# A mixture-of-experts tail with half tiles: rows stand still and 256 weight columns stream, on one core

**Profile.** One profiled execution on the slowest core, in us unless ns is written; L12 is line 12 of the kernel. 1 busy time (PEld: TensorE's weight loads), 2 busy tenths in 40 slices (PEclk: granted clock), 3 DMA queues, 4 the chain that ended last, 5 costly groups with the idle time before them and its releaser, 6 DMA issues.

```text
span 540.7 us, 11863 instructions
## 1 busy us (share of the span) xinstructions
PE 498.2 (92%) x3802; PEld 456.5 (84%) x3802; DVE 382.5 (71%) x847; ACT 311.9 (58%) x734; POOL 382.5 (71%) x343
## 2 busy tenths in 40 slices
PE   6988999979969998999989879999999999999992
PEld 5646787757757898999988879999999999999992
DVE  1489788997996378867688888766665666565661
ACT  1225456536525375686564556676777767776661
POOL 1426666368667288899777879987778777887981
PEclk8999999998987999999999999999999999999997
DMA  8999882001102300221301211221121112111101
GB/s 264 349 392 411 349 322 86 19 21 56 45 21 75 104 16 28 33 50 42 60 12 30 57 36 42 51 40 32 32 39 19 30 30 30 21 23 29 13 11 19
DMA packets 32123, 45.16 MB, mean 84 GB/s; under 512 B 9693, under 2 KB 28253, under 8 KB 31837
## 3 DMA queue, kind: packets, MB, share of 16 engines
q1 hardware_dynamic: 24535, 34.66, 18.7%
q0 software_dynamic: 6576, 8.92, 9.6%
q10 hardware_dynamic: 960, 0.94, 0.6%
HBM read 33.50 MB, written 21.82 MB: 102 GB/s over the span
## 4 chain that ended last, share of the span: by engine, by line
PE 45%; DVE 11%; POOL 3%; issue 2%; ACT 2%; DVEq 1%; ACTq 0%; POOLq 0%
PE ps_gu L1658 30%; PE ps_y L1675 13%; DVE w_lo L1527 2%; POOL w_lo L1464 2%; DVE ps_gu L1532 1%; DVE hid_lo L1536 1%; PE ps_x L1645 1%; ACT hid_hi L1411 1%; DVE y_out L1555 1%; DVEq L1324 1%; POOL out_x L1473 1%; DVE total L408 1%; PE ps_y L649 1%; ACT w_hi L1390 1%; DVE step_two L573 0%
## 5 line engine op out<-in xcount | busy, mean ns | idle before, releaser
L1464 POOL TENSOR_TENSOR w_lo<-w,w_hi 128x512 fp32r<-128x512 f32 x152 | 212.2, 1443 | 61.0 <-ACT w_hi L1390 60.2
L1658 PE MATMUL ps_gu<-xt_hi,w_hi 128*128 128x256 f32 (+1 forms) x608 | 172.5, 284 | 1.7 <-POOL w_lo L1464 1.5
L1658 PE MATMUL ps_gu<-xt_lo,w_hi 128*128 128x256 f32 (+1 forms) x608 | 170.5, 280 | 0.0
L1658 PE MATMUL ps_gu<-xt_hi,w_lo 128*128 128x256 f32 (+1 forms) x608 | 170.4, 280 | 0.0
L1658 PEld LDWEIGHTS ps_gu<-xt_hi,w_hi 128*128 128x128 f32 x608 | 114.8, 189 | 3.3 <-POOL w_lo L1464 2.9
L1658 PEld LDWEIGHTS ps_gu<-xt_hi,w_lo 128*128 128x128 f32 x608 | 114.8, 189 | 0.0
L1658 PEld LDWEIGHTS ps_gu<-xt_lo,w_hi 128*128 128x128 f32 x608 | 114.6, 189 | 0.0
L1532 DVE TENSOR_TENSOR ps_gu<-act_g,ps_gu 128x256 f32<-128x256 f32 (+1 forms) x152 | 61.5, 405 | 54.2 <-ACT act_g L1404 49.9
L1390 ACT CAST w_hi<-w 128x512 fp32r x152 | 94.0, 619 | 8.3 <-issue 8.2
L1404 ACT ACTIVATE act_g<-ps_gu 128x256 f32<-128x256 f32 (+1 forms) x152 | 56.1, 369 | 71.7 <-PE ps_gu L1658 70.3
L1675 PE MATMUL ps_y<-w_hi,hid_hi 128*128 128x256 f32 x280 | 81.5, 291 | 9.7 <-DVE hid_lo L1536 9.7
(11 more groups left out here) (197 smaller groups left out, 767.5 us busy)
## 6 DMA issues: line engine op xcount, KB each, us to landing
grouped<-in_pad SPq DMA_DIRECT2D x1, 10296.0 KB
w<-in_L_ffn_w SPq DMA_DIRECT2D x8, 1024.0 KB, 13.1
w2s<-in_L_ffn_w SPq DMA_DIRECT2D x4, 1024.0 KB, 13.8
xg<-grouped SPq DMA_DIRECT2D x16, 256.0 KB, 2.7
out_x<-xall SPq DMA_DIRECT2D x8, 256.0 KB
xall<-in_x SPq DMA_DIRECT2D x1, 1024.0 KB, 12.4
xall<-in_x SPq DMA_DIRECT2D x1, 768.0 KB, 10.4
ctxT<-in_ctx_t SPq DMA_DIRECT2D x1, 616.0 KB, 6.2
```

The costliest lines, as they stand in the source:

```text
L1464: pool.tensor_tensor(w_lo[:, f % NB], unit_weights(e, f), w_hi[:, f % NB].bitcast(F32), ALU.subtract).then_inc(w_lo_done, 1)
L1658: mm = pe.matmul(ps_gu[f % NB][:, m, 0:n], lhs, rhs[:, a, c, 0:n], start=(k == 0), stop=(k % (3 * DC) == 3 * DC - 1), skip_group_check=True)
```

**Old kernel.**

| what | value |
| --- | --- |
| median of 3 runs | 542.57 us (541.62 to 542.62) |
| the profiled execution's own time | 542.53 us |
| its span in the profile | 540.7 us |
| PE (TensorE) busy | 498.2 us, 92% of the span |
| PEld (weight load) busy | 456.5 us, 84% |
| DVE (VectorE) busy | 382.5 us, 71% |
| ACT (ScalarE) busy | 311.9 us, 58% |
| POOL (GpSimd) busy | 382.5 us, 71% |
| chain that ended last: PE, DVE, POOL | 45%, 11%, 3% of the span |
| mean granted TensorE clock | 0.972 of full speed |

**Task.**

```python
x = x + tanh(g_xattn[0]) * xattn(layernorm(x), ctx_1024, ...)      # 8 x 256 tokens of 256
# then, on T = 2048 tokens, E = 4 experts, each token goes to its 2 best:
h = silu(einsum('td,edf->etf', xf, w1)) * einsum('td,edf->etf', xf, w3)   # d = 256, f = 1024
expert_out = einsum('etf,efd->etd', h, w2)
out = einsum('te,etd->td', gates, expert_out)
x = x + tanh(g_ffn[0]) * out
```

**Modification.** For the three slots of 128 rows alone, a function `short` replaces `slot` on TensorE, ScalarE and VectorE. In `up` the slot's rows (`xt_hi`, `xt_lo`) are the stationary operand, and gate and up weights stream together, 256 columns: 6 matmuls in place of 12. The hidden block then has the rows on the partitions, so VectorE writes silu(gate) * up into `act_g` in SBUF, and TensorE transposes it (`turn_hidden`) into the PSUM bank of the unit, behind `up` of the next unit. ScalarE's high part and VectorE's low part read that bank, one unit later than before. VectorE copies the high part of every second pair of w2; ScalarE keeps the others. GpSimd's work is as before.

```diff
@@ -1311,6 +1311,7 @@
         w_hi_done, w_lo_done, w2_hi_done, w2_lo_done = sem("w_hi_done"), sem("w_lo_done"), sem("w2_hi_done"), sem("w2_lo_done")
         up_done, silu_done, hid_done, hid_hi_done, hid_lo_done = sem("up_done"), sem("silu_done"), sem("hid_done"), sem("hid_hi_done"), sem("hid_lo_done")
         down_done, y_scaled = sem("down_done"), sem("y_scaled")
+        hid_turned, w2_copied = sem("hid_turned"), sem("w2_copied")
         added = [sem(f"added{i}") for i in range(2)]
 
 
@@ -1323,14 +1324,19 @@
             at = slot_expert[0:1, s:s + 1] if isinstance(s, int) else slot_expert[0:1, bass.ds(s, 1)]
             return eng.value_load(at, min_val=0, max_val=E - 1)
 
-        def run_slots(slot):
+
+        def short_unit(s, f):
+            return FC * (s - FULLS) + f
+
+        def run_slots(slot, short):
             for s in range(UNROLLED):
                 slot(s, s % 2)
             with slot.engine.Fori(0, PAIRS) as j:
                 for i in range(2):
                     slot(2 * j + UNROLLED + i, (UNROLLED + i) % 2)
-            for s in range(FULLS - 1, SLOTS):
-                slot(s, s % 2)
+            slot(FULLS - 1, (FULLS - 1) % 2)
+            for s in range(FULLS, SLOTS):
+                short(s, s % 2)
 
         def tiles_of(s):
             return 1 if isinstance(s, int) and s >= FULLS else TH
@@ -1438,6 +1444,36 @@
                         if isinstance(s, int):
                             routing(u)
 
+                def short_hidden_hi(s, f):
+                    act.wait_ge(hid_turned, short_unit(s, f) + 1)
+                    act.wait_ge(down_done, FC * s + f - NB + 1)
+                    act.copy(hid_hi[:, f % NB, 0:P], ps_gu[f % NB][:, 0, 0:P]).then_inc(hid_hi_done, 1)
+
+                def short(s, a):
+                    last = s == SLOTS - 1
+                    e = expert_of(act, s)
+                    for f in range(FC):
+                        u, v = FC * s + f, short_unit(s, f)
+                        if v > 1:
+                            act.wait_ge(hid_turned, v - 1)
+                        silu(u, f, P)
+                        if f:
+                            short_hidden_hi(s, f - 1)
+                        elif s > FULLS:
+                            short_hidden_hi(s - 1, FC - 1)
+                        if f % 4 == 0:
+                            w2_hi_of(s, e, f // 2)
+                        if f < FC - AHEAD:
+                            weights_hi(u + AHEAD, e, f + AHEAD)
+                        elif not last:
+                            if f == FC - AHEAD:
+                                e_after = expert_of(act, s + 1)
+                            weights_hi(u + AHEAD, e_after, f + AHEAD - FC)
+                        if f == 5 and not last:
+                            x_hi(s + 1, 1 - a)
+                    if last:
+                        short_hidden_hi(s, FC - 1)
+
                 def routing(u):
                     k = NG - 1
                     if u in (18, 19, 20, 21):
@@ -1455,7 +1491,7 @@
                 x_hi(0, 0)
                 for f in range(1, AHEAD):
                     weights_hi(f, e, f)
-                run_slots(slot)
+                run_slots(slot, short)
 
             @block.gpsimd
             def _(pool):
@@ -1577,6 +1613,44 @@
                             x_lo(s + 1, 1 - a)
                         if isinstance(s, int):
                             routing(u)
+
+                def short_hidden(u, f):
+                    dve.wait_ge(silu_done, u + 1)
+                    dve.tensor_tensor(act_g[:, f % 2, 0:P], act_g[:, f % 2, 0:P], ps_gu[f % NB][:, 1, 0:P], ALU.mult).then_inc(hid_done, 1)
+
+                def short_hidden_lo(s, f):
+                    dve.wait_ge(hid_hi_done, FC * s + f + 1)
+                    dve.tensor_tensor(hid_lo[:, f % NB, 0:P], ps_gu[f % NB][:, 0, 0:P], hid_hi[:, f % NB, 0:P].bitcast(F32), ALU.subtract).then_inc(hid_lo_done, 1)
+
+                def short_w2(s, e, q):
+
+                    n = 2 * (s - FULLS) + q // 2 + 1
+                    if q % 2 == 0:
+                        dve.wait_ge(w2_hi_done, FC // 2 * FULLS + n)
+                    else:
+                        dve.wait_ge(down_done, FC * s + 2 * q - 2)
+                        dve.tensor_copy(w2_hi[:, 1], pair_w2(e, q)).then_inc(w2_copied, 1)
+                        dve.wait_ge(w2_copied, n)
+                    dve.tensor_tensor(w2_lo[:, q % 2], pair_w2(e, q), w2_hi[:, q % 2].bitcast(F32), ALU.subtract).then_inc(w2_lo_done, 1)
+
+                def short(s, a):
+                    last = s == SLOTS - 1
+                    e_before = expert_of(dve, s - 1)
+                    e = expert_of(dve, s)
+                    for f in range(FC):
+                        short_hidden(FC * s + f, f)
+                        if f:
+                            short_hidden_lo(s, f - 1)
+                        elif s > FULLS:
+                            short_hidden_lo(s - 1, FC - 1)
+                        if f % 2 == 0:
+                            short_w2(s, e, f // 2)
+                        if f == 1:
+                            scale(s - 1, 1 - a, e_before)
+                        if f == 5 and not last:
+                            x_lo(s + 1, 1 - a)
+                    if last:
+                        short_hidden_lo(s, FC - 1)
 
                 def routing(u):
                     k = NG - 2 if u < 14 else NG - 1
@@ -1690,6 +1764,37 @@
                         if isinstance(s, int):
                             routing(u)
 
+                def short_up(u, f, a):
+                    pe.wait_ge(w_lo_done, u + 1)
+                    pe.wait_ge(hid_lo_done, u - NB + 1)
+                    for c in range(DC):
+                        xh, xl = (x[:, a, c, 0:P] for x in (xt_hi, xt_lo))
+                        wh, wl = (w[:, f % NB, c::DC, :] for w in (w_hi, w_lo))
+                        for i, (lhs, rhs) in enumerate(((xh, wh), (xl, wh), (xh, wl))):
+                            mm = pe.matmul(ps_gu[f % NB][:, :, 0:P], lhs, rhs, start=(c == 0 and i == 0), stop=(c == DC - 1 and i == 2))
+                    mm.then_inc(up_done, 1)
+
+                def turn_hidden(s, f):
+                    pe.wait_ge(hid_done, FC * s + f + 1)
+                    pe.transpose(ps_gu[f % NB][:, 0, 0:P], act_g[:, f % 2, 0:P], ident).then_inc(hid_turned, 1)
+
+                def short(s, a):
+                    pe.wait_ge(x_lo_done, s + 1)
+                    for f in range(FC):
+                        short_up(FC * s + f, f, a)
+                        if f:
+                            turn_hidden(s, f - 1)
+                        elif s > FULLS:
+                            turn_hidden(s - 1, FC - 1)
+                        if f >= 2:
+                            down(s, f - 2, a)
+                        else:
+                            down(s - 1, FC - 2 + f, 1 - a)
+                        if f == 5 and s < SLOTS - 1:
+                            turn_in(s + 1, 1 - a)
+                    if s == SLOTS - 1:
+                        turn_hidden(s, FC - 1)
+
                 def routing(u):
                     if u == 1:
                         rank(pe, NG - 2)
```

**Outcome.** The kernel needs nearly the same time, 0.41% more.

The changed kernel is slower by 0.4%: a median of 546.95 us over 28 runs against 544.46 us over 28 runs of the kernel before, ratio 1.0041 with a 95% interval of 1.002 to 1.0061. The prediction started from the first three runs of the kernel before, 542.57 us, and its 539.1 us is 0.9936 of them. Single executions of the kernel before lie between 541.5 and 550.5 us, with mean granted clocks of TensorE from 0.975 to 0.953; the ratio leaves the disturbed ones out. The profiled execution took 543.84 us, with a span of 542.0 us.

A forecast was written before the change was run, and what follows sets the result against it. GpSimd was to become the limit at 37.5 us: 4.0 us gained, 0.8 more from the last unit, less 0.4 for its turn and about 1 for waits, net 3.4 to 3.6 us. Forecast 539.1 us, range 537.2 to 541.3.

The forecast's parts named there:

- Six matmuls of 256 columns in 0.71 us, a transpose in 0.11 us: TensorE in the 128-row slots: six 256-column matmuls cost about 0.71 us, a transpose adds 0.11, saving 0.47 us a unit.
- TensorE's busy time in the 24 units was to fall by 11 us: Last 24 units: a unit needs 1.2 us of TensorE, 0.47 us less, or 11 us over all; most can't be had.
- GpSimd becomes the limit, at 37.5 us: Last 24 units: GpSimd keeps 35.7 us of work, plus 0.6 for gaps around DMAs and 1.2 for VectorE's copies.
- The last low part was to land 37.5 us into the 24 units: GpSimd's last low part lands some 37.5 us into the stretch, not 41.5, where the last unit started: 4.0 us gained.
- 1.2 us for VectorE's copies beside GpSimd: Last 24 units: an estimated 1.2 us added to GpSimd's time for VectorE's six new copies, which also work on SBUF.
- 1 us for GpSimd's waits for ScalarE: Last 24 units: about 1 us lost as GpSimd waits for ScalarE, whose high parts queue behind the turned hidden block.
- It ends slower only if VectorE slows GpSimd much: Slower case, chance 0.05: low parts at 1.66 us bring GpSimd to 41.1 us; with longer hand-overs, about 543.5 us.
- 0.4 us for the last turn: Last unit: the turn between the product and the high part costs 0.4 us.
- The faster last unit: Last unit: gate and up take 0.71 us, not 1.54, which gains 0.8 us.

**Why the prediction was wrong.**

The forecast was 3.5 us less than before; the measured time is some 2.2 us more, going by the ratio.

**The main cause.** GpSimd's low parts of the gate and up weights, where they follow one another without a pause, lock VectorE out of its operations on w2, and with TensorE made faster the chain behind VectorE has no slack left to hide it. In the changed kernel a subtraction of 0.69 us took 4.69 us and a copy of 0.42 us took 3.88 us, both beside four low parts of GpSimd in a row; TensorE, ScalarE and in the end GpSimd itself waited 2 to 3 us behind each. With VectorE's operand moved to PSUM, and all of the work done, none was held (0.689 us at most), and the stretch from the transposes for the first short slot to the end took 57.0 us. With the operand in SBUF it took 61.8 us, in the changed kernel 61.0 us and in the kernel before 58.8 us. With GpSimd's low parts cut to a quarter and VectorE's work whole, no operation on w2 took over 0.965 us.

**Six matmuls of 256 columns in 0.71 us, a transpose in 0.11 us: right.** Undisturbed units of the changed kernel show 0.72, 0.11 and 0.36 us:

```profile
509.80 0.11 PE ps_gu L1779
509.90 0.36 PE ps_y L1749 x3
510.26 0.72 PE ps_gu L1774 x6
```

TensorE's busy time in the 24 units was to fall by 11 us. It fell from 42.2 to 35.3 us, part of it at half clock; with the low part of w2 left out, and the clock full, it was 32.0 us, 10.3 less.

**GpSimd becomes the limit, at 37.5 us: right as a bound, not reached.** GpSimd has 36.0 us of work in the stage, as forecast. The last low part was to land 37.5 us into the 24 units. With VectorE's two operations on w2 taken out of the way it landed 37.3 us in, and the kernel took 0.9904 of the time before, where 0.9936 was predicted; that kernel does less work. In the changed kernel GpSimd stands idle 8.9 us, and its last low part landed 43.7 us in, where 41.5 was the value before.

**1.2 us for VectorE's copies beside GpSimd: this step failed.** The prediction saw that both engines work on SBUF and charged the collision to GpSimd, as a few tenths of a us for each of six copies. It went the other way: GpSimd's total for these low parts is nearly the same (212.9 us over the kernel, 212.2 before), and VectorE lost 11.0 us, the sum of what its held operations take over 0.69 and 0.42 us (1.65, 1.42, 4.69, 3.88 and 1.80 us, and two copies of 0.68). The loss was 3.1 us in the same 24 units before: the subtraction was already exposed, and one of twelve took 3.26 us. TensorE worked on through that one; its only wait there, 0.86 us, ended 0.3 us after that hold began and was for GpSimd. The page of the kernel before had the sign, a mean of 947 ns for an operation that mostly takes 0.69:

```profile
L1527 DVE TENSOR_TENSOR w_lo<-w2s,w_hi 128x512 fp32r<-128x512 f32 x76 | 71.9, 947 | 9.5 <-ACT w_hi L1397 8.9
```

Runs of four low parts stand in the kernel before as well, two in these units, three after the change. How much of the increase comes from faster units and how much from where the operations happen to fall wasn't separated.

**1 us for GpSimd's waits for ScalarE: the term that was far too small.** It measured 7.1 us. Two of the waits, 2.13 and 3.13 us, are the ends of the two long holds: VectorE held, no hidden block, TensorE and ScalarE waiting, no new high part for GpSimd. The rest is 1.8 us, and with the low part of w2 left out all of it was 1.9 us, so the term was near without the holds. With 7.1 us in the sum, and nothing for the copies on GpSimd's side, the last low part lands 43.4 us in; it landed 43.7 us in.

**"It ends slower only if VectorE slows GpSimd much": the wrong engine.** The way to a slower kernel was through the in-order chain behind VectorE, not through GpSimd's rate.

**0.4 us for the last turn: right.** The way from the last unit's matmuls to the end grew by 0.5 us. The faster last unit gave 0.5 us, where 0.8 was forecast.

**The clock was not in the sum.** Before the change TensorE's granted clock is full throughout the 24 units; after it the mean there is 0.92. It is at 1.2 GHz, half of 2.4, for some 3.5 us behind the wait of 2.23 us and about as long behind the one of 2.67 us, and six matmuls then take 1.28 us in place of 0.72. How much of the 2.3 us lost is this and how much the holds alone wasn't separated. With only VectorE's copy added to the kernel before, the clock fell to half behind an idle 1.38 us and stayed so for the last six units, and the kernel took 1.0162 of the time before: there the units at half clock account for most of the cost. The Trainium skill, on its page "TensorE: Matmul & The Clock Gate", section "What's actually happening", has half rate as the state of an idle TensorE, which activity releases. The trace agrees that the clock fell behind a wait; it differs in that TensorE, busy 10.00 of 10 us, wasn't released for 20 us in the kernel with the copy alone.

**What to carry to other kernels.**

When a change makes one engine faster, ask what the next limit does without a pause: here unbroken runs of GpSimd's subtractions on SBUF held VectorE operations that read two SBUF operands, or copy SBUF to SBUF, for up to 4.7 us in this kernel, and everything queued behind them on VectorE. Look for one instruction whose longest duration is several times its median: that is a collision that is waiting for less slack. A remedy that was measured is to take one operand from PSUM; keeping such operations out of a latency chain, or off VectorE, should do the same but wasn't tried.

**What the runs showed of the hardware that was not expected.**

- A VectorE operation was held not for one GpSimd instruction (1.28 us where it stands alone) but for the rest of a run of them: 4.69, 5.29, 4.33 and 3.88 us beside runs of four, each ending 0.3 to 0.6 us after the run. The run took no longer for it: 5.52 us beside the hold of 4.69 us, 5.54 us in the kernel without the low part of w2.
- The long holds stood beside low parts whose records overlap. The hold of 3.26 us in the kernel before ended 0.55 us after such a chain of three, though a fourth low part, begun 0.14 us behind the chain, was already running.
- VectorE's operations with one operand in PSUM were never held: all 24 products of the hidden block (SBUF and PSUM into SBUF) took 0.27 to 0.29 us in the changed kernel, also beside GpSimd.
- With the copy alone in the old form, TensorE, busy all of the time, stayed at half its clock for 20 us and to the end; in the changed kernel, behind a longer wait and with fewer matmuls, the clock was full again some 4 us later. And a wait alone doesn't tell whether the clock falls: in the kernel without w2's low part, and in the one with the operand in PSUM, TensorE stood idle 1.41, 1.57 and 1.44 us and the clock stayed full through all units. What makes the difference wasn't found.
